# Prologue of an SSM plus two-layer local-attention kernel: other PSUM banks for unit 1, five buffers in the weight ring, and an earlier rounding of w2

## The edit

- Unit 1's scores alternate between two pairs of PSUM banks (all four of psX). Its value product moves to psF bank 1 and its row sums to psF bank 2, so the projection blocks n = 10 to 19 have psF bank 3 alone, and n = 20 to 31 have banks 3 and 0 in turn. The waits of `pe_ssm` follow: block n of 11 to 20 waits for the eviction of block n-1.
- In units 0 and 1 the value product is computed as in the later units: 64 columns for each head of a pair, side by side, and the row sums by separate matmuls with a block of ones (`pe_ones_step`). Before, one matmul of 128 columns per head gave both, with ones stored in `vx`. The logarithm of the sums and the product with their reciprocal are one instruction each where they were two.
- In unit 1's slots the value product stands ahead of the projection block.
- The scaling of y for n = 0 to 15 (`pool_y`) goes from GpSimd to ScalarE (`act_y`).
- At the start the normalization of a block of x stands right behind its statistics, on VectorE and on ScalarE, and a logarithm on one column stands ahead of them on ScalarE.
- The ring of weights has five buffers; the fifth lies in a tensor of its own, and `vx` is smaller.
- The second quarter of w2's first layer is rounded without the wait for the third w1 tile, and the kept tile 4 of the last units is loaded before the loop over the last ring entries.

```diff
--- before.py
+++ after.py
@@ -47,6 +47,7 @@
+WR = 5
 KEPT = [4, 6, 8, 10, 12, 14, 16, 18, 20]
...
@@ -201,11 +207,12 @@
         self.big = sb('big', [128, 11264], F32)
+        self.wx = sb('wx', [128, 1408], F32)
         self.gel = sb('gel', [128, 2, C], BF16)
...
         self.kT = sb('kT', [128, 2, 4, C], BF16)
-        self.vx = sb('vx', [128, 2, 4, 4, 192], BF16)
+        self.vx = sb('vx', [128, 2, 4, 4, 128], BF16)
...
@@ -331,8 +340,10 @@
     def wring(self, n):
-        o = 5632 + (n % 4) * 1408
-        return self.big[:, o:o + 1408].bitcast(BF16)
+        i = n % WR
+        if i == 4:
+            return self.wx[:].bitcast(BF16)
+        return self.big[:, 5632 + i * 1408:7040 + i * 1408].bitcast(BF16)
@@ -391,7 +402,9 @@
     def ssm_bank(self, n):
-        return self.psF[:, 1 + n % 3, :]
+        if n < 10:
+            return self.psF[:, 1 + n % 3, :]
+        return self.psF[:, 0 if n >= 20 and n % 2 == 1 else 3, :]
@@ -450,13 +463,17 @@
-    def abank(self, e):
-
-        return self.psX[:, 2 + e, :]
+    def abank(self, g):
+
+        return self.psX[:, 2, :] if g == 0 else self.psF[:, 1, :]
+
+    def rbank(self, g):
+
+        return (self.psX[:, 3, :], self.psF[:, 2, :], self.psF[:, 0, :])[min(g, 2)]
...
-        o = 2 * ((s - s0(g)) % 2) if g >= 2 else 0
+        o = 2 * ((s - s0(g)) % 2) if g >= 1 else 0
         return self.psX[:, o:o + 2, :]
...
@@ -578,8 +595,8 @@
     l = f // NC
-    if n >= 4:
-        f4, r4 = RING[n - 4]
+    if n >= WR:
+        f4, r4 = RING[n - WR]
         if r4 < NJ:
@@ -591,20 +608,20 @@
             src = bass.AP(k.b_w1.tensor, l * W1PN + JOFF[r] + h * 64 * JW[r], [[JW[r], 64], [1, JW[r]]])
-            s.dma_start(out=dst[h * 64:h * 64 + 64, 0:JW[r]], in_=src).then_inc(k.ld_w[n % 4], 16)
+            s.dma_start(out=dst[h * 64:h * 64 + 64, 0:JW[r]], in_=src).then_inc(k.ld_w[n % WR], 16)
     else:
...
             s.wait_ge(k.pc_w2[l][m // 4], 32)
-        if f == 0 and m < 4:
-            s.wait_ge(k.v_pad, 5)
+        if f == 0 and m < WR:
+            s.wait_ge(k.v_pad, 6)
         o = l * W2PN + m * W2MN
-        s.dma_start(out=dst[:, 0:2688], in_=bass.AP(k.b_w2.tensor, o, [[2688, 128], [1, 2688]])).then_inc(k.ld_w[n % 4], 16)
-        s.dma_start(out=dst[0:42, 2688:2816], in_=bass.AP(k.b_w2.tensor, o + 128 * 2688, [[128, 42], [1, 128]])).then_inc(k.ld_w[n % 4], 16)
+        s.dma_start(out=dst[:, 0:2688], in_=bass.AP(k.b_w2.tensor, o, [[2688, 128], [1, 2688]])).then_inc(k.ld_w[n % WR], 16)
+        s.dma_start(out=dst[0:42, 2688:2816], in_=bass.AP(k.b_w2.tensor, o + 128 * 2688, [[128, 42], [1, 128]])).then_inc(k.ld_w[n % WR], 16)
 def w_count(n):
-    return (n // 4 + 1) * 32
+    return (n // WR + 1) * 32
...
@@ -655,7 +672,7 @@
         for r in range(30):
-            sp_w(k, s, f * 30 + r + 4)
+            sp_w(k, s, f * 30 + r + WR)
             if g < NU:
@@ -665,7 +682,8 @@
                     sp_tab(k, s, g + 1)
-    for n in range((NU - 2) * 30 + 4, len(RING)):
+    sp_kept(k, s, KEPT[0])
+    for n in range((NU - 2) * 30 + WR, len(RING)):
         f, r = RING[n]
@@ -696,8 +714,16 @@
     if m == 0:
-        t.wait_ge(k.g_y, c * 8 + 8)
-    if n >= 3:
+        t.wait_ge(*y_made(k, c * 8 + 7))
+    if n == 21:
+        t.wait_ge(k.v_nb, 1)
+    if n >= 21:
+        t.wait_ge(k.a_ys, n - 1)
+    elif n == 10:
+        t.wait_ge(k.a_ys, 9)
+    elif n >= 11:
+        t.wait_ge(k.a_ys, n)
+    elif n >= 3:
         t.wait_ge(k.a_ys, n - 2)
@@ -757,7 +783,7 @@
             t.wait_ge(k.v_wo, 8)
-    elif g < 2:
+    elif g == 0:
         t.wait_ge(k.a_exp, s)
@@ -769,18 +795,37 @@
-def pe_av(k, t, g, p, tt):
+def pe_av_step(k, t, g, p, tt):
...
     t.wait_ge(k.v_mk, s + 1)
-    if tt == 0 and p >= 1:
-        t.wait_ge(k.v_od, g * 4 + p)
     pr = k.prob(g, s)
...
         for e in range(2):
-            ins = t.matmul(k.abank(e)[:, q0 * 128:q1 * 128], k.vx[:, ring, kb, p, e * 64:e * 64 + 128], pr[:, e, q0 * 128:q1 * 128], start=tt == 0, stop=tt == nst(g) - 1)
+            ins = t.matmul(k.abank(g)[e * 64:e * 64 + 64, q0 * 128:q1 * 128], k.vx[:, ring, kb, p, e * 64:e * 64 + 64], pr[:, e, q0 * 128:q1 * 128], start=tt == 0, stop=tt == nst(g) - 1, tile_position=(0, e * 64))
     ins.then_inc(k.mm_p, 1)
+
+
+def pe_ones_step(k, t, g, p, tt):
+
+    pr = k.prob(g, sidx(g, p, tt))
+    q0 = first_col(g, tt)
+    for e in range(2):
+        ins = t.matmul(k.rbank(g)[e * 64:e * 64 + 64, q0:512], k.ones[:, 0:64], pr[:, e, q0:512], start=tt == 0, stop=tt == nst(g) - 1, tile_position=(0, e * 64))
+    return ins
+
+
+def pe_av(k, t, g, p, tt):
+
+    if tt == 0 and p >= 1:
+        t.wait_ge(k.v_od, g * 4 + p)
+    if g == 0 and p == 0 and tt == 0:
+        t.wait_ge(k.ld_const, 3 * 16)
+    if g == 1 and p == 0 and tt == 0:
+        t.wait_ge(k.a_ys, 10)
+    pe_av_step(k, t, g, p, tt)
+    pe_ones_step(k, t, g, p, tt).then_inc(k.mm_r, 1)
@@ -790,14 +835,7 @@
     for tt in range(nst(g)):
-        s = sidx(g, p, tt)
-        t.wait_ge(k.v_mk, s + 1)
-        pr = k.prob(g, s)
-        for prev, kb, q0, q1 in parts(g, tt):
-            ring = (g - 1) % 2 if prev else g % 2
-            for e in range(2):
-                ins = t.matmul(k.psF[e * 64:e * 64 + 64, 1, q0 * 128:q1 * 128], k.vx[:, ring, kb, p, e * 128:e * 128 + 64], pr[:, e, q0 * 128:q1 * 128], start=tt == 0, stop=tt == nst(g) - 1, tile_position=(0, e * 64))
-        ins.then_inc(k.mm_p, 1)
+        pe_av_step(k, t, g, p, tt)
@@ -805,14 +843,11 @@
         for e in range(2):
-            ins = t.matmul(k.psF[e * 64:e * 64 + 64, 0, :], k.ones[:, 0:64], k.psb(g, p)[:, e, :], start=True, stop=True, tile_position=(0, e * 64))
+            ins = t.matmul(k.rbank(g)[e * 64:e * 64 + 64, :], k.ones[:, 0:64], k.psb(g, p)[:, e, :], start=True, stop=True, tile_position=(0, e * 64))
         ins.then_inc(k.mm_r, 1)
...
     for tt in range(nst(g)):
-        pr = k.prob(g, sidx(g, p, tt))
-        q0 = first_col(g, tt)
-        for e in range(2):
-            ins = t.matmul(k.psF[e * 64:e * 64 + 64, 0, q0:512], k.ones[:, 0:64], pr[:, e, q0:512], start=tt == 0, stop=tt == nst(g) - 1, tile_position=(0, e * 64))
+        ins = pe_ones_step(k, t, g, p, tt)
     ins.then_inc(k.mm_r, 1)
...
@@ -930,11 +965,11 @@
             pe_ln(k, t, 0, 2 * b - 1)
-        if b < 21:
-            pe_ssm(k, t, 10 + b)
         p, tt = divmod(b - 1, 6)
...
             pe_av(k, t, 1, p, tt)
+        if b < 21:
+            pe_ssm(k, t, 10 + b)
     pe_ssm(k, t, 31)
@@ -1008,6 +1043,22 @@
+def y_made(k, n):
+
+    return (k.a_y, n + 1) if n < 16 else (k.g_y, n - 15)
+
+
+def act_y(k, a, n):
+
+    c, kt = divmod(n, 8)
+    a.wait_ge(k.v_scan, n + 1)
+    if n == 0:
+        a.wait_ge(k.mm_x, NT)
+    if n == 8:
+        a.wait_ge(k.mm_t, 16)
+    a.activation(k.ysb(c, kt), k.scan(n), AF.Identity, scale=k.cols[:, CB + kt:CB + kt + 1]).then_inc(k.a_y, 1)
+
+
 def act_te(k, a, g, i):
...
@@ -1108,32 +1156,24 @@
     if g < 2 and s >= 4:
-        a.wait_ge(k.mm_p, s - 3)
+        a.wait_ge(k.mm_r, s - 3)
     if g >= 2 and i >= 8:
         a.wait_ge(k.mm_p, s - 7)
-        a.wait_ge(k.mm_r, (g - 2) * 4 + (i - 8) // nst(g) + 1)
+        a.wait_ge(k.mm_r, sums(g, (i - 8) // nst(g) + 1))
     a.activation(k.prob(g, s)[:, :, q0:512], k.sbank(g, s)[:, :, q0:512], AF.Exp, bias=k.ebias[:, l:l + 1]).then_inc(k.a_exp, 1)
...
-    r = k.rsum(p)
-    if g >= 2:
-        a.wait_ge(k.mm_r, (g - 2) * 4 + p + 1)
-    else:
-        a.wait_ge(k.mm_p, sidx(g, p, nst(g) - 1) + 1)
+    a.wait_ge(k.mm_r, sums(g, p + 1) if g >= 2 else sidx(g, p, nst(g) - 1) + 1)
     if p >= 2:
         a.wait_ge(k.v_od, g * 4 + p - 1)
-    if g >= 2:
-        a.activation(r, k.psF[:, 0, :], AF.Ln).then_inc(k.a_lns, 1)
-        return
-    a.activation(r[0:64, :], k.abank(0)[64:128, :], AF.Ln).then_inc(k.a_lns, 1)
-    a.activation(r[64:128, :], k.abank(1)[0:64, :], AF.Ln).then_inc(k.a_lns, 1)
+    a.activation(k.rsum(p), k.rbank(g), AF.Ln).then_inc(k.a_lns, 1)
...
-    a.wait_ge(k.a_lns, 2 * (g * 4 + p) + 2 if g < 2 else 16 + (g - 2) * 4 + p + 1)
+    a.wait_ge(k.a_lns, g * 4 + p + 1)
     a.activation(k.rsum(p), k.rsum(p), AF.Exp, scale=-1.0).then_inc(k.a_r, 1)
@@ -1187,22 +1227,20 @@
     a.activation(k.ah[:], k.cols[:, CA:CA + 8], AF.Tanh).then_inc(k.a_tanh, 1)
+    a.activation(k.pre[:], k.cols[:, CEPS:CEPS + 1], AF.Ln)
     for x in range(4):
         act_bn_rstd(k, a, x)
+        act_xn(k, a, x)
         if x >= 1:
-            act_xn(k, a, x - 1)
-        if x >= 2:
-            act_ue(k, a, x - 2)
-        if x == 1:
+            act_ue(k, a, x - 1)
+        if x == 0:
             a.dma_start(out=k.identb[:], in_=k.d_identb).then_inc(k.ld_const, 16)
...
             a.dma_start(out=k.mask[:], in_=k.d_mask).then_inc(k.ld_const, 16)
-    act_xn(k, a, 3)
-    act_ue(k, a, 2)
+    act_ue(k, a, 3)
     act_bn_rstd(k, a, 4)
     act_xn(k, a, 4)
-    act_ue(k, a, 3)
     act_bn_rstd(k, a, 5)
@@ -1234,6 +1272,9 @@
             act_te(k, a, 1, b - 4)
```

(86 more changed lines are left out.)

## What the kernel has to compute

```python
xn = layernorm(x)
# branch 1: a linear recurrence over the tokens, then a 1024 x 1024 projection
y_t = tanh(a) * y_{t-1} + b * xn_t
ssm = y @ w_out.T + b_out
# branch 2: two layers, each
h = shift_token(x)                 # the second half of the features one token back
q, k, v = split(h @ wqkv)          # 8 heads of 64
q, k = rotary_xpos(l2norm(q) * q_scale, l2norm(k) * k_scale)
x = x + local_attention(q, k, v) @ wo      # window 512, looks one window back
h = layernorm(shift_token(x)) * g + b
a, g = split(h @ w1 + b1)
x = x + (a * gelu(g)) @ w2 + b2
out = x_in + ssm + branch2
```

## The kernel as it stood

| what | value |
|---|---|
| median of 3 runs | 1414.13 us (1411.8 to 1414.4) |
| profiled execution, its own time | 1415.21 us |
| its span on the slowest core, core 4 | 1413.7 us |
| spans of the 8 cores | 1400.1 to 1413.7 us |
| mean granted TensorE clock | 0.989 to 0.995 of full speed |
| TensorE busy | 1338.4 us (95%) |
| VectorE / ScalarE / GpSimd busy | 55% / 43% / 23% |
| TensorE on the chain that ended last | 81% |
| DMA on that chain | 7% |

### Its profile

One profiled execution on the slowest core, in us unless ns is written; L12 is line 12 of the kernel. 1 busy time (PEld: TensorE's weight loads), 2 busy tenths in 40 slices (PEclk: granted clock), 3 DMA queues, 4 the chain that ended last, 5 costly groups with the idle time before them and its releaser, 6 DMA issues.

```text
span 1413.7 us, 22181 instructions; the slowest of 8 cores (1400.1 to 1413.7 us)
## 1 busy us (share of the span) xinstructions
PE 1338.4 (95%) x6920; PEld 606.7 (43%) x6920; DVE 773.6 (55%) x1384; ACT 606.4 (43%) x858; POOL 321.5 (23%) x287
## 2 busy tenths in 40 slices
PE   4667998999999999999999999999999999999998
PEld 2333333444444444444444444444444444444443
DVE  4869765465746666464346575565746574421221
ACT  5764575525534353524353364435462463420110
POOL 4657450131003110130004000220003000076720
PEclk9989999999999999999999999999999999999999
DMA  9999996899966996598958995596355536979954
GB/s 206 210 122 124 140 129 133 182 164 217 171 149 134 203 210 136 141 185 221 180 143 156 231 181 147 121 204 202 100 142 140 149 100 146 230 186 241 299 159 140
DMA packets 79105, 239.39 MB, mean 169 GB/s; under 512 B 12816, under 2 KB 13200, under 8 KB 75792
## 3 DMA queue, kind: packets, MB, share of 16 engines
q1 hardware_dynamic: 48880, 165.95, 42.5%
q0 software_dynamic: 26128, 65.28, 34.9%
q10 hardware_dynamic: 3984, 6.75, 1.6%
HBM read 278.05 MB, written 50.59 MB: 232 GB/s over the span
## 4 chain that ended last, share of the span: by engine, by line
PE 81%; DMA 7%; DVE 4%; issue 4%; ACT 3%; POOL 0%; SPq 0%; DVEq 0%; ACTq 0%; POOLq 0%
PE psF L893 22%; PE psF L874 19%; PE psF L877 18%; PE psX L731 7%; DMA big<-w_b 5%; PE psX L827 3%; PE psF L703 3%; PE psX L768 3%; PE psF L799 2%; DMA big<-x 1%; PE psF L731 1%; PE psF L868 1%; PE psX L844 1%; PE psX L782 1%; PE psX L746 1%
## 5 line engine op out<-in xcount | busy, mean ns | idle before, releaser
L1548 DVE SCALAR_TENSOR_TENSOR big<-psF,cols,gel 128x512 bf16<-128x512 f32 (+1 forms) x176 | 132.1, 750 | 343.7 <-PE psF L877 235.5
L893 PE MATMUL psF<-big 128*128 128x512 bf16 x1408 | 315.3, 379 | 0.0
L874 PE MATMUL psF<-stgF,big 128*128 128x512 bf16 x1200 | 283.5, 379 | 8.4 <-DMA big<-w_b 7.4
L877 PE MATMUL psF<-stgF,big 128*128 128x512 bf16 x1200 | 283.5, 379 | 0.0
L1153 ACT ACTIVATE gel<-psF,cols 128x512 bf16<-128x512 f32 x168 | 114.5, 682 | 219.4 <-PE psF L874 219.2
L893 PEld LDWEIGHTS psF<-big 128*128 128x128 bf16 x1408 | 132.5, 98 | 169.9 <-issue 18.2
L877 PEld LDWEIGHTS psF<-stgF,big 128*128 128x128 bf16 x1200 | 117.4, 98 | 141.6
L874 PEld LDWEIGHTS psF<-stgF,big 128*128 128x128 bf16 x1200 | 114.1, 98 | 142.0 <-issue 15.8
L1115 ACT ACTIVATE tmp<-psX,ebias 128x1024 bf16<-128x1024 f32 (+1 forms) x104 | 104.5, 1038 | 77.6 <-PE psX L768 77.5
L731 PE MATMUL psX<-wq,stgA 128*128 128x512 bf16 x576 | 136.1, 379 | 0.0
L1733 POOL TENSOR_SCALAR ri<-ss 128x8 f32<-128x8 f32 x64 | 16.7, 260 | 487.2 <-DVE ss L1443 481.7
(11 more groups left out here) (179 smaller groups left out, 1533.1 us busy)
## 6 DMA issues: line engine op xcount, KB each, us to landing
big<-w_b SPq DMA_DIRECT2D x300, 256.0 KB
big<-w_b SPq DMA_DIRECT2D x64, 672.0 KB
wq<-wqo_b SPq DMA_DIRECT2D x16, 1024.0 KB, 7.2
w_b<-w1p POOLq DMA_DIRECT2D x4, 2752.0 KB, 51.3
w_b<-w2p POOLq DMA_DIRECT2D x8, 1376.0 KB, 24.3
w_b<-w1p POOLq DMA_DIRECT2D x8, 1376.0 KB, 25.2
wq<-wqo POOLq DMA_DIRECT2D x9, 1024.0 KB, 16.3
big<-x SPq DMA_DIRECT2D x16, 512.0 KB, 13.1
```

What stands on the lines that cost most here:

```text
L874: ins = t.matmul(k.psF[0:ln, b + 1, :], w[:, (8 + kt) * ln:(9 + kt) * ln], k.stgF[:, f % 2, kt, :], start=kt == 0, stop=kt == 7)
L877: ins = t.matmul(k.psF[0:ln, b, :], w[:, kt * ln:(kt + 1) * ln], k.stgF[:, f % 2, kt, :], start=kt == 0, stop=kt == 7)
L893: ins = t.matmul(k.w2bank(m), k.wring(n)[:, j * 128:(j + 1) * 128], k.hid(j), start=j == 0, stop=j == NJ - 1)
L1548: v.scalar_tensor_tensor(k.hid(j)[0:ln, :], k.psF[0:ln, 2 * (j % 2), :], k.cols[0:ln, col:col + 1], k.gel[0:ln, j % 2, :], ALU.add, ALU.mu ...
```

## On the chip

The edit cost 1.3% of the run time.

The changed kernel takes 1433.38 us (median of four executions) against 1413.44 us of the kernel before, run on the same chip: a ratio of 1.0134, with a 95% interval of 1.0117 to 1.0152. It is slower by about 19 us. One of the four executions, 1577.2 us, had a lower granted clock on one die (0.875 to 0.890) and is in the median but not in the ratio; the other three took 1431.1 to 1435.1 us.

What follows compares the result with a forecast made beforehand. TensorE, close to full, was taken to bound most of the main loop, unchanged; unit 1 became a closed loop. 12 - 6 - 2.5 - 2 = +1.5 us, plus about 1 us, led to 1416.5 us, between 1406 and 1424.

Steps and rivals of the forecast that it cites:

- 12 us lost in unit 1: Unit 1, projection blocks 11 to 20: sharing one PSUM bank makes a closed loop, 42 us against 29.95, 12 us more.
- 1 us more beside it: Unit 1: about 1 us more, as the value product in front of the block meets its mask and product sooner.
- 10.5 us of gains: Weight waits and prologue: 6 us from the fifth buffer, 2.5 from earlier x blocks, 2 from unit 0's products.
- forecast as 42 us for ten blocks: Unit 1: eight slots of 4.2 us (34 us), one without scores about 2.7, one with the logarithm about 5.4.
- The scaling of y on ScalarE moves little: Scaling of y moved to ScalarE: claimed, with the earlier rounding, to move little; no size given.
- The fifth buffer takes away 6 of 7.4 us: Ring of weights: another tile's time between issue and use removes some 6 of the 7.4 us w1 waits.
- The first blocks of x earlier: 2.5 us: Prologue: earlier normalization and a table already there save an estimated 2.5 of the 26.8 us that the transposes wait.
- Unit 0 saves three products, 2 us: Unit 0: one product of 0.68 us saved for each of three pairs, 2 us.

## Afterwards

### Why the prediction was right in its direction and wrong in its size

The forecast was 1416.5 us, between 1406 and 1424, rather slower than not: 12 us lost in unit 1, 1 us more beside it, and 10.5 us of gains. The kernel takes 1433.4. The loss in unit 1 was foreseen, with its mechanism. The step that failed is the gains: of the 10.5 us the profiles show 1.1 us in the main loop, no more than the scatter of the cores, and none ahead of it; with the two costly parts of the change put back the kernel takes 1.0005 (0.9994 to 1.0015) of the time before. Two terms that were put at nothing cost as well: the lower clock behind the idle time of the loop, 2.5 us, and what the moved scaling of y lets GpSimd do, 2 to 3 us.

**Main cause: a closed loop in unit 1.** Projection blocks 11 to 20 have one PSUM bank, so a block waits for the eviction of the block before. On ScalarE that eviction stands behind the exp of the slot, which needs scores that TensorE runs behind that same block. From the start of block 10 (the first projection block of unit 1) to that of block 20 the changed kernel takes 44.9 us on the mean of the eight cores instead of 29.9. With unit 1's banks, waits and order on TensorE put back together, it takes 29.9 again and the kernel 1416.0 us: 16.5 of the 19 us. With only the eviction moved ahead of the exp, and bank and order on TensorE as changed, it takes 33.6 us, which shows that most of the loss runs through the order on ScalarE. The Trainium skill, page "PSUM — Partial Sum Buffer", section "Engine vs sequencer instructions", says that ScalarE's queue is strictly first in, first out. By that rule, the trace agrees: a block is finished at 209.24 us and ScalarE is idle until 209.72, but it does not evict the block then; it runs the exp first, from 209.72, and the eviction behind it, from 210.73.

**The size of the loop, forecast as 42 us for ten blocks.** Where every one of these blocks ran at the high clock (core 4, each block 1.9 us) they took 42.4 us. A full slot took 4.11 us, of which 2.15 from the start of the scores to the end of the eviction, 0.14 of handing over and 1.82 of the block (forecast 2.15, 0.25 and 1.8). The slot without scores took 3.0 us and the one with the logarithm 5.1 (forecast 2.7 and 5.4). The first slot took 5.5 us, as TensorE waits there 0.8 and 1.0 us for VectorE, the second time for the mask that the value product in front of the block needs, which is the 1 us forecast beside the loop. What was left out is what the idle time does to the clock. On seven of the eight cores one to three blocks took 2.4 to 3.6 us instead of 1.9, and the mean is 2.5 us longer. In the kernel with the scaling of y back on GpSimd no block was slow on seven cores, and they took the same 42.4 us. The granted clock around a slow block, by windows of the slowest core (last columns: PEclk, DMA share, GB/s):

```profile
185.00:195.00 10.00, 6.48 (x36) 2.20 (x34) 7.17 (x10) 5.00 (x8) 5.75 (x4) 0.98 1.06 142
195.00:205.00 10.00, 8.45 (x24) 2.36 (x24) 4.19 (x5) 4.08 (x7) 3.72 (x3) 0.51 0.60 94
```

0.51 of full speed is the lower of the two levels, 1.2 GHz. Just ahead of it TensorE had stood idle for 3.11 us, in the slot where ScalarE does a logarithm and its exp ahead of the eviction. Cores 0, 1 and 4 had the same wait and kept the high clock, and on cores 0, 1, 5 and 7 a block was slow right behind waits of 1 us and less, so this wait alone does not decide it.

**"The scaling of y on ScalarE moves little": this failed, by 2 to 3 us.** The scaling itself fits into ScalarE's idle time. But GpSimd, rid of it, reaches its DMA starts and the table of unit 2 some 4 us earlier, at 125 us, while VectorE does the last ropes (the rotary step on q and k), for which TensorE waits. Two operations of 0.42 us took 2.57 and 2.62 us there, and TensorE waited 3.75 us, on all eight cores. With the scaling back on GpSimd that wait is gone, block 10 starts 2.6 us earlier (165.8 instead of 168.4) and the kernel gains 3.4 us. With GpSimd held until the last rope, and the scaling left on ScalarE, the wait is gone as well, block 10 starts 1.7 us earlier and the kernel gains 3.0 us. With the scaling put back where unit 1 is as before, it gains 1.7 us (1.0005 instead of 1.0017). The intervals of each pair overlap, so the size is less sure than the wait.

The kernel before paid for the same work of GpSimd too, but less, as it fell on a mask (start us, us, slowest core of the kernel before):

```profile
130.60 2.95 POOL L1722 TENSOR_TENSOR tab<-stage,qsk 128x1024 bf16<-128x1024 f32 x1
131.63 2.08 DVE L1486 TENSOR_TENSOR tmp<-tmp,mask 128x256 bf16<-128x256 bf16 x1
133.85 0.48 PE L782 MATMUL psX<-tmp,vx 128*128 128x384 bf16 x2 [1.63 <-DVE tmp L1486]
```

For the table the Trainium skill has the mechanism, page "SBUF — State Buffer", section "SBUF: two separate sides": VectorE with two inputs in SBUF and a GpSimd operation that reads SBUF share a port, and the second of them blocks for the whole of the first. The trace agrees: in the changed kernel the table ran from 127.93 to 130.29 us, and the last operation of the rope, started at 127.96, ended at 130.58, 0.3 us behind it. The stretch beside the DMA starts, at 125.28 to 127.85, is shown by the trace, and its mechanism stays open.

**"The fifth buffer takes away 6 of 7.4 us": the step was mis-sized.** The 7.4 us were the waits of one core, the slowest. Counted from 255 us on, the eight cores waited 0 to 5.9 us for weights, 2.4 on the mean, and 1.7 after the change. From the first w1 matmul to the end the change gains 1.1 us. With four buffers and all else as changed the waits are 5.3 us on the mean and that stretch is 4.0 us longer: the buffer does work, but most of what it repairs was not there in the kernel before.

**"The first blocks of x earlier: 2.5 us": lost on the way.** The first QKV matmul starts at 25.0 us instead of 26.0 on the mean of the cores, a head start of 0.9 us. By the first transpose of q it is 45.4 against 45.5: the head start is gone.

**"Unit 0 saves three products, 2 us": the waits went, the time did not.** TensorE's waits for these products fell from 2.5 to 0.1 us on the mean of the cores, as forecast. But the value product and its separate row sums take TensorE 7.3 us in unit 0 instead of 6.3, a term that the forecast left out, and the rope's wait took the place of the products': between 45 us and block 10 all waits of TensorE come to 30.5 us before and 30.4 after. So block 10 is later by 3.3 us for TensorE's own work: the 1.0 us of the row sums, and 21.8 us at the lower clock level instead of 17.5, which at half the speed is about 2.1 us (an estimate).

**The sum.** Forecast: 12 - 6 - 2.5 - 2 + 1, about 2.5 us. On the mean of the cores: 3.3 ahead of block 10 (where 4.5 less were forecast), 14.9 in the loop and 0.3 behind it (13 forecast), and 1.1 less in the main loop (6 less forecast), 17.4 us. Of the 14.9 us between forecast and outcome 2.2 lie in unit 1, 7.8 ahead of it and 4.9 in the main loop.

### What to carry to other kernels

When a change takes buffers away from one chain to give them to another, walk the chain that lost them once around through every engine's program order: an eviction that waits behind an operation of the next round makes a loop, whose length is a sum of latencies and not the busy time of any engine. A gain that rests on a wait must be read on all cores, and a wait that goes is time gained only if no other wait or slower work takes its place. And ask of an engine that is relieved what it will do earlier, and beside what.

### What the runs showed of the hardware

- VectorE's operations from SBUF to SBUF stretch while GpSimd starts DMAs, not only while it computes: 0.42 us became 2.57 us beside DMA starts alone, a scan of 1.27 us became 2.77 us, and a mask of 0.28 us became 3.98 us beside DMA starts and a table of 2.36 us.
- The same wait of TensorE, 3.11 us, was followed by the lower clock level on five cores of the changed kernel and not on the other three. Equal programs so took 42.4 to 46.2 us for the same ten blocks, in one execution.
- Ahead of block 10 the wait of 3.75 us for the stretched rope was followed by the lower level on all eight cores of the changed kernel, the wait of 1.63 us for the stretched mask on none of the kernel before.
